# Softmax attention: transposing parts of q and k by DMA from SBUF to SBUF instead of on TensorE

## What was changed

The parts are laid out with q and k apart (side ahead of j), and so are qkv and left. SyncE issues transposing DMAs from parts into one tile qkT, which takes the place of kT and qT: one for K and one for Q of an image in its "prep" window, and one for each half of q once its shift is in. The TensorE transposes, their PSUM banks and the ScalarE copies are gone. TensorE waits on the DMA semaphores ahead of the first peak matmul, the first score, and the score in the middle. The qkv copy on ScalarE now writes a strided output, and the moving operands of the peak and score matmuls are four pieces of 128.

```diff
-S_MISC = {3: ("xlT", "attT"), 4: ("qkv0",), 5: ("qkv1",), 6: ("high",), 7: ("xl4T",), 8: ("route",),
-          9: ("experts0", "experts1"), 10: ("experts2", "experts3"), 11: ("low",), 12: ("k0",), 13: ("k1",), 14: ("q0",),
-          15: ("q1",)}
+S_MISC = {3: ("xlT", "attT"), 4: ("qkv0",), 5: ("qkv1",), 7: ("xl4T",), 8: ("route",),
+          9: ("experts0", "experts1"), 10: ("experts2", "experts3")}
...
-        qkv = sb("qkv", [P, J, QKV])
-        left = sb("left", [P, J, 2 * C])
-        parts = sb("parts", [P, 3, J, 2, H, SLOTS, D], BF16)
-        qT = sb("qT", [P, 3, 2, S], BF16)
-        kT = sb("kT", [P, 3, 2, S], BF16)
+        qkv = sb("qkv", [P, 3, J, C])
+        left = sb("left", [P, 2, J, C])
+        parts = sb("parts", [P, 3, 2, J, H, SLOTS, D], BF16)
+        qkT = sb("qkT", [P, 3, 2, J, 2, P], BF16)
...
+            def turn(slot, side, js, signal):
+                source = parts[:, slot, side, js, :, :, :].rearrange("p j h s d -> p (j h s d)")
+                sp.dma_start_transpose(qkT[:, slot, side, js, :, :].rearrange("p j g t -> p (j g) t"),
+                                       source).then_inc(signal, 16)
+
             def body(win):
+                if "own" in win.on:
+                    sp.wait_ge(shift_made, 2 * win.w + 2)
+                    turn(win.slot("own"), 0, slice(J // 2, J), turned_high)
                 if win.stores:
                     store(win.image("prev") - 1)
+                if "next" in win.on:
+                    sp.wait_ge(shift_made, 2 * win.image("next") + 1)
+                    turn(win.slot("next"), 0, slice(0, J // 2), turned_low)
+                if "prep" in win.on:
+                    q = win.image("prep")
+                    if q == 0:
+                        sp.wait_ge(ones_made, 6)
+                    sp.wait_ge(split_step, 4 * q + 4)
+                    sp.wait_ge(spread_made, 7 * q + 7)
+                    wait(sp, s_made, win.s0)
+                    for side in (1, 0):
+                        turn(win.slot("prep"), side, slice(0, J), turned)
...
-                    take(f"qkv{a}", qkv[:, 4 * a:4 * a + 4, :].rearrange("p j c -> p (j c)"), tile(f"qkv{a}")[:, 0:4 * QKV])
-
-                def copy_turned(name, out):
-                    take(name, out, s16(win.s[name][1]))
-
-                def copy_shifted(name, slot, half):
-                    take(name, qT[:, slot, :, half * HALF:(half + 1) * HALF],
-                         s16(win.s[name][1]).rearrange("p (g q) -> p g q", g=2))
+                    take(f"qkv{a}", qkv[:, :, 4 * a:4 * a + 4, :].rearrange("p k r c -> p r k c"),
+                         tile(f"qkv{a}")[:, 0:4 * QKV].rearrange("p (r k c) -> p r k c", k=3, c=C))
...
-                    pe.matmul(seat(n)[:, :], kT[rows, win.slot("own"), h // 2, kb * P:(kb + 1) * P],
-                              qT[rows, win.slot("own"), h // 2, qc * HALF:(qc + 1) * HALF],
+                    if n == 0:
+                        arrived(turned_low, 16 * (o + 1))
+                    elif n == EXPS // 2:
+                        arrived(turned_high, 16 * (o + 1))
+                    pe.matmul(seat(n)[:, :].rearrange("p (j t) -> p j t", t=P), qkT[rows, win.slot("own"), 1, kb, h // 2, :],
+                              qkT[rows, win.slot("own"), 0, qc * J // 2:(qc + 1) * J // 2, h // 2, :],
...
-                    pe.matmul(free_bank((m, r))[:, :], qT[rows, slot, g, j * P:(j + 1) * P],
-                              kT[rows, slot, g, half * HALF:(half + 1) * HALF], start=True, stop=True).then_inc(k_made, 1)
+                    pe.matmul(free_bank((m, r))[:, :].rearrange("p (j t) -> p j t", t=P), qkT[rows, slot, 0, j, g, :],
+                              qkT[rows, slot, 1, half * J // 2:(half + 1) * J // 2, g, :],
+                              start=True, stop=True).then_inc(k_made, 1)
...
-                            arrived(s_used, win.settled)
+                            arrived(turned, 32 * (nx + 1))
...
-                def turn_parts(name, side, g):
-                    if name == "k0":
-                        pe.wait_ge(split_step, 4 * q + 4)
-                        pe.wait_ge(ones_made, 6)
-                        arrived(spread_made, 7 * q + 7)
-                    bank, slot = seat(name), win.slot("prep")
-                    for j in range(J):
-                        ins = pe.transpose(bank[:, :].bitcast(BF16)[:, j * P:(j + 1) * P],
-                                           parts[:, slot, j, side, 2 * g:2 * g + 2, :, :].rearrange("p h s d -> p (h s d)"),
-                                           ident16[:, :])
-                    ins.then_inc(s_made, 1)
-
-                def turn_shifted(name, i, slot, high):
-                    arrived(shift_made, 2 * i + high + 1)
-                    bank = seat(name)
-                    for g in range(2):
-                        for jj in range(J // 2):
-                            ins = pe.transpose(bank[:, :].bitcast(BF16)[:, g * HALF + jj * P:g * HALF + (jj + 1) * P],
-                                               parts[:, slot, high * J // 2 + jj, 0, 2 * g:2 * g + 2, :, :]
-                                               .rearrange("p h s d -> p (h s d)"), ident16[:, :])
-                    ins.then_inc(s_made, 1)
 
```

More of the change, by code:

```diff
@@ L1604 @@
                FIRST + 2: {1: ("cO",), 5: ("cU",), 8: ("cS0",), 12: ("cS1",)}}
-S_MISC_TOGETHER = {3: ("xlT",), 4: ("qkv0",), 5: ("qkv1",), 11: ("low",), 15: ("k0", "k1", "q0", "q1")}
-FIRST_NEXT = frozenset(("prep", "next"))
-ROLE = {"xlT": "prep", "attT": "prev", "high": "own", "qkv0": "prep", "qkv1": "prep", "low": "next", "xl4T": "prev",
+ROLE = {"xlT": "prep", "attT": "prev", "qkv0": "prep", "qkv1": "prep", "xl4T": "prev",
         "route": "prev", "experts0": "prev", "experts1": "prev", "experts2": "prev", "experts3": "prev",
-        "k0": "prep", "k1": "prep", "q0": "prep", "q1": "prep", "o0": "own", "o1": "prev", "proj": "prev"}
+        "o0": "own", "o1": "prev", "proj": "prev"}
 def roles(w):
@@ L1616, in misc @@
 def misc(table, a, on):
-    if table is S_MISC and on == FIRST_NEXT:
-        table = S_MISC_TOGETHER
     return [name for name in table.get(a, ()) if ROLE[name] in on]
@@ L1814, in softmax_attention_and_router_layer @@
             sem("split_step"), sem("rest_made"), sem("spread_made"), sem("v_made"))
+        turned, turned_low, turned_high = sem("turned"), sem("turned_low"), sem("turned_high")
         peak_step, shift_max, shift_step, shift_made = (
@@ L1847, in image @@
             return ap[i:i + 1, :, :].rearrange("b (j p) c -> p (b j) c", p=P)
-        def s16(bank):
-            return p_s[bank][:, :].bitcast(BF16)
         @block.sync
@@ L1874, in clear @@
                 for u in range(3):
-                    pool.memset(parts[:, u, :, 1, :, SHIFT, 0:3], 1.0).then_inc(ones_made, 1)
+                    pool.memset(parts[:, u, 1, :, :, SHIFT, 0:3], 1.0).then_inc(ones_made, 1)
                     pool.memset(v_pad[:, u, :, :, D:D + 1], 1.0).then_inc(ones_made, 1)
             def both(u, s):
-                return parts[:, u, :, :, :, s, :].rearrange("p j a h d -> p j (a h) d")
+                return parts[:, u, :, :, :, s, :].rearrange("p a j h d -> p (a j h) d")
             def slot(u, s, side):
-                return parts[:, u, :, side, :, s, :]
+                return parts[:, u, side, :, :, s, :]
             def shift_parts(i, u, high):
@@ L1896, in part @@
                 def part(k):
-                    return parts[:, u, js, 0, :, SHIFT, k]
+                    return parts[:, u, 0, js, :, SHIFT, k]
                 pool.wait_ge(shift_max, 2 * i + high + 1)
@@ L1923, in split_first @@
                 q, u = win.image("prep"), win.slot("prep")
-                qk = qkv[:, :, 0:2 * C].rearrange("p j (a d) -> p j a d", d=D)
-                rest = left[:, :, :].rearrange("p j (a d) -> p j a d", d=D)
+                qk = qkv[:, 0:2, :, :].rearrange("p a j (h d) -> p (a j h) d", d=D)
+                rest = left[:, :, :, :].rearrange("p a j (h d) -> p (a j h) d", d=D)
                 pool.wait_ge(split_step, 4 * q + 1)
@@ L1942, in split_second @@
                         pool.tensor_copy(slot(u, s, side), slot(u, 3, side)).then_inc(spread_made, 1)
-                pool.memset(parts[:, u, :, 0, :, SHIFT, 0:3], 0.0).then_inc(spread_made, 1)
+                pool.memset(parts[:, u, 0, :, :, SHIFT, 0:3], 0.0).then_inc(spread_made, 1)
                 wait(pool, summed, 16 * (q - 2))
@@ L1946, in split_second @@
                 pool.tensor_copy(v_pad[:, u, :, :, 0:D],
-                                 qkv[:, :, 2 * C:3 * C].rearrange("p j (h d) -> p j h d", d=D)).then_inc(v_made, 1)
+                                 qkv[:, 2, :, :].rearrange("p j (h d) -> p j h d", d=D)).then_inc(v_made, 1)
             def body(win):
@@ L2032, in copy_misc @@
                         copy_chunks(name, xl4T)
[L2033 to L2036, removed]
                     elif name in ("qkv0", "qkv1"):
```

(15 more changed lines are left out.)

## What the kernel has to compute

```python
qkv = (x @ W_qkv + b_qkv).reshape(b, n, H, D, 3)      # n = 1024, H = 4, D = 8
qkv = jnp.transpose(qkv, (4, 0, 2, 1, 3))
q, k, v = (qkv[0], qkv[1], qkv[2])
scores = jnp.einsum('bhnd,bhmd->bhnm', q, k) * (1.0 / np.float32(np.sqrt(e)))
att = jax.nn.softmax(scores, axis=-1)
out = jnp.einsum('bhnm,bhmd->bhnd', att, v)
out = jnp.transpose(out, (0, 2, 1, 3)).reshape(b, n, e)
return out @ W_proj + b_proj
```

## Where the time went without the edit

| stretch of the slowest core, us | length | TensorE busy | VectorE busy | ScalarE busy | GpSimd busy | granted TensorE clock |
|---|---|---|---|---|---|---|
| whole span | 976.7 | 769.4 | 707.6 | 624.3 | 412.1 | 0.900 |
| 470 to 500 | 30 | 21.41 | 23.97 | 5.14 | 4.72 | 0.60 |
| 500 to 530 | 30 | 27.04 | 23.96 | 3.55 | 5.76 | 0.52 |
| 600 to 652 | 52 | 48.17 | 46.66 | 43.45 | 21.71 | 1.00 |
| 652 to 704 | 52 | 48.10 | 46.61 | 43.45 | 21.70 | 1.00 |
| 905 to 977 | 72 | 46.50 | 17.16 | 40.95 | 16.39 | 0.85 |

### Profiler output for the unedited kernel

One profiled execution on the slowest core, in us unless ns is written; L12 is line 12 of the kernel. 1 busy time (PEld: TensorE's weight loads), 2 busy tenths in 40 slices (PEclk: granted clock), 3 DMA queues, 4 the chain that ended last, 5 costly groups with the idle time before them and its releaser, 6 DMA issues.

```text
span 976.7 us, 20765 instructions; the slowest of 8 cores (965.9 to 976.7 us)
## 1 busy us (share of the span) xinstructions
PE 769.4 (79%) x6076; PEld 328.9 (34%) x6076; DVE 707.6 (72%) x1321; ACT 624.3 (64%) x974; POOL 412.1 (42%) x543
## 2 busy tenths in 40 slices
PE   1339278799888888746689999999998999988973
PEld 1333053254344344335225333333333333322221
DVE  6445455888888875763786888989898999888123
ACT  1233118788888788920203687888888887977861
POOL 7420426677677656612420212343535344313231
PEclk9999568899999999975565899999999999999995
DMA  8600220000000000000000000000000000000000
GB/s 240 200 3 14 46 56 7 6 2 6 7 2 1 2 1 2 1 1 1 1 0 1 2 1 1 1 8 1 7 2 6 2 6 2 2 6 1 7 6 5
DMA packets 28326, 16.36 MB, mean 17 GB/s; under 512 B 22508, under 2 KB 25341, under 8 KB 28221
## 3 DMA queue, kind: packets, MB, share of 16 engines
q1 hardware_dynamic: 27627, 14.99, 6.1%
q10 hardware_dynamic: 594, 0.05, 0.0%
HBM read 12.94 MB, written 2.10 MB: 15 GB/s over the span
## 4 chain that ended last, share of the span: by engine, by line
PE 34%; DVE 8%; issue 5%; ACT 3%; POOL 1%; DVEq 0%; POOLq 0%; ACTq 0%
PE d_p_o L2113 10%; PE d_p_s L2098 7%; PE d_p_k L2125 7%; DVE d_peaks L2297 6%; ACT d_wt L1989 2%; PE d_p_s L2214 2%; PE d_p_s L2172 1%; PE d_p_s L2086 1%; PE d_p_s L2162 1%; PE d_p_s L2153 1%; POOL d_rstd L1916 1%; PE d_p_k L820 1%; PE d_p_k L2147 1%; PE d_p_s L2182 1%; ACT d_answers L1985 0%
## 5 line engine op out<-in xcount | busy, mean ns | idle before, releaser
L2297 DVE TENSOR_REDUCE d_peaks<-d_p_k 128x1 f32<-128x512 f32 x512 | 323.0, 682 | 37.3 <-PE d_p_k L2125 34.7
L1989 ACT ACTIVATE d_wt<-d_p_s 128x512 f32<-128x512 f32 x512 | 277.1, 612 | 57.8 <-PE d_p_s L2098 56.7
L2125 PE MATMUL d_p_k<-d_kT,d_qT 64*128 64x512 bf16 x512 | 177.4, 408 | 28.3 <-DVE d_peaks L2297 23.6
L2098 PE MATMUL d_p_s<-d_qT,d_kT 64*128 64x512 bf16 x512 | 164.2, 386 | 1.1
L1108 ACT ACTIVATE b_wt<-b_sq 128x2048 f32<-128x2048 f32 (+3 forms) x96 | 140.0, 1481 | 8.7 <-PE b_p_o L1190 8.5
L2113 PE MATMUL d_p_o<-d_wt,d_v_pad 128*32 128x512 f32 x1024 | 137.9, 611 | 3.9 <-ACT d_o_sb L1994 3.3
L1016 POOL TENSOR_TENSOR b_sq<-b_sq 128x1024 f32<-128x1024 f32 (+1 forms) x64 | 109.9, 1738 | 53.0 <-DVE b_sq L1355 52.9
L1092 ACT ACTIVATE b_sq<-b_p_s 128x1024 f32<-128x1024 f32 (+2 forms) x128 | 95.5, 758 | 43.6 <-PE b_p_s L1177 41.4
L1190 PE MATMUL b_p_o<-b_wt,b_v_pad 128*32 128x512 f32 (+3 forms) x768 | 88.2, 534 | 0.4 <-ACT b_wt L1108 0.4
L1355 DVE TENSOR_TENSOR b_sq<-b_p_s,bc_tri 128x1024 f32<-128x1024 f32 (+1 forms) x64 | 68.4, 1086 | 26.2 <-PE b_p_s L1177 25.6
L2098 PEld LDWEIGHTS d_p_s<-d_qT,d_kT 64*128 64x128 bf16 x512 | 39.7, 93 | 136.8 <-issue 125.7
(11 more groups left out here) (308 smaller groups left out, 1199.1 us busy)
## 6 DMA issues: line engine op xcount, KB each, us to landing
a_w<-in_L_conv_W SPq DMA_DIRECT2D x16, 512.0 KB, 13.4
a_xt<-in_x SPq DMA_DIRECT2D x4, 256.0 KB, 5.1
t<-a_rows SPq DMA_DIRECT2D x4, 256.0 KB, 2.9
b_x_in<-t SPq DMA_DIRECT2D x8, 128.0 KB, 2.4
out<-d_result SPq DMA_DIRECT2D x8, 128.0 KB, 2.3
bc_hankel<-in_pos_ext SPq DMA_DIRECT2D x1, 512.0 KB, 12.3
bias_whole<-in_b_late SPq DMA_DIRECT2D x1, 456.0 KB, 3.6
bias_whole<-in_b_silu SPq DMA_DIRECT2D x1, 288.0 KB, 11.2
```

The lines of the kernel that those rows point to most:

```text
L1989: act.activation(wt[:, n % RING, :], tile(n)[:, :], ACT.Exp, scale=SCALE).then_inc(s_used, 1)
L2098: pe.matmul(seat(n)[:, :], kT[rows, win.slot("own"), h // 2, kb * P:(kb + 1) * P], qT[rows, win.slot("own"), h // 2, qc * HALF:(qc + 1) * ...
L2125: pe.matmul(free_bank((m, r))[:, :], qT[rows, slot, g, j * P:(j + 1) * P], kT[rows, slot, g, half * HALF:(half + 1) * HALF], start=True, s ...
L2297: dve.tensor_reduce(peaks[:, m, r:r + 1], bank((m, r))[:, :], X, ALU.max).then_inc(k_used, 1)
```

## A guess before measuring

VectorE's 64 reductions, 43.6 us an image, were taken as the floor, with idle time where TensorE's peak matmuls come late. 974.6 - 21 (5 x 3 + 4 x 1.5) + 4 = 958 us, range 940 to 990.

## Timing with the edit

The kernel needs nearly the same time, 0.46% less.

The kernel after takes 971.44 us (median of 13 runs) against 975.37 us (13 runs of the kernel before, beside them): a ratio of 0.9954, 95% interval 0.9938 to 0.9971. The ratio compares fast runs alone and leaves out three runs of the kernel after (979.96 to 1,009.53 us) in which the cores of one die had a lower granted clock, so it stands for 4.5 us where the medians differ by 3.9. The gain is 4.5 us; 17 us were forecast.

What follows compares the result with a forecast made beforehand.

Steps and rivals of the forecast that it cites:

- 17 us were forecast: Whole kernel: gain expected in going from 974.6 to 958 us, chance of faster 0.64.
- five full windows: Middle of the softmax stage: VectorE wins some 3 us of idle time in each, 5 x 3 us in the sum.
- four thinner ones: Windows round the full ones in the softmax stage: about 1.5 us won in each, 4 x 1.5 us.
- 4 us lost at the start of the stage: Start: the transfer of image 0 has nothing to hide behind; 4 us taken off the gain, an estimate.
- The step that failed: Full windows: transposes stand between peak matmuls, so without them VectorE wins most of 3.7 us idle an image, some 3 us.
- their 3.7 us: TensorE, each image: 48 transposes at 77 ns each, 3.7 us, which the change takes off the engine.
- The transfers hide: Softmax windows: 1.25 MB an image lands in 10.5 us, against 26 us of room, an estimated 22 for K and Q.
- my price: DMA transfers: 34 ns of one engine per 256 B piece; 4,900 pieces on 16 engines take 10.5 us.
- The slow path named as the other side: Transfers at a quarter rate, 42 us against 26: about seven windows wait some 16 us each, about 1,065 us; slower 0.28.
- the room: Softmax stage, last low-half shift part to next window: 26 us for transfers to land, an estimated 22 for K and Q.

## Looking back

### Why the prediction was wrong in size and right in direction

The softmax stage goes image by image: a window is the time from one image to the next, and a full one has the layer norm and q, k, v of one image, the query maxima of a second, the scores of a third and the router of a fourth at work at once. The forecast was 958 us: 3 us less in each of five full windows and 6 us less in all in four thinner ones round them, with 4 us lost at the start of the stage. Measured: 971.44 us against 975.37, a ratio of 0.9954, which is 4.5 us faster. The way of the change was right; the mechanism in the full windows, which carried 15 of the 17 us, was not.

- **The step that failed** is that VectorE would win back most of its 3.7 us of idle time an image once the transposes left TensorE. It won 0.1 us: a full window takes 52.8 us before and 52.7 after. VectorE's idle time does end with a peak matmul (one that computes the scores whose maxima VectorE takes), but the transposes are not what makes that matmul late. In the last part of the image they fill a wait that TensorE has anyway for a free peak bank, a PSUM bank that VectorE has read out. The timeline of the kernel before, core 7, where transposes stand:

```profile
684.82 0.62 PE L2172 MATMUL d_p_s<-dc_ident,d_parts 128*128 128x128 bf16 x8
...
685.20 2.48 DVE L2297 TENSOR_REDUCE d_peaks<-d_p_k 128x1 f32<-128x512 f32 x4
...
686.03 0.37 PE L2125 MATMUL d_p_k<-d_kT,d_qT 64*128 64x512 bf16 x1 [0.26 <-DVE d_peaks L2297]
...
686.45 1.06 PE L2113 MATMUL d_p_o<-d_wt,d_v_pad 128*32 128x512 f32 x8
...
687.98 2.48 DVE L2297 TENSOR_REDUCE d_peaks<-d_p_k 128x1 f32<-128x512 f32 x4 [0.31 <-PE d_p_k L2125]
...
687.99 0.62 PE L2172 MATMUL d_p_s<-dc_ident,d_parts 128*128 128x128 bf16 x8
```

and of the kernel after, core 1, the same place:

```profile
677.12 2.48 DVE L2269 TENSOR_REDUCE d_peaks<-d_p_k 128x1 f32<-128x512 f32 x4
...
677.95 0.37 PE L2126 MATMUL d_p_k<-d_qkT 64*128 64x512 bf16 x1 [0.67 <-DVE d_peaks L2269]
...
678.38 1.07 PE L2114 MATMUL d_p_o<-d_wt,d_v_pad 128*32 128x512 f32 x8
...
679.90 2.48 DVE L2269 TENSOR_REDUCE d_peaks<-d_p_k 128x1 f32<-128x512 f32 x4 [0.30 <-PE d_p_k L2126]
```

  A loop closes over four reductions: VectorE frees a bank, TensorE fills it, multiplies with V for 1.07 us while only three peak banks hold work, and VectorE has a hole of 0.3 us until the next peak. The eight transposes (0.62 us) stand ahead of the wait for the bank. Without them that wait grows (0.26 to 0.67 us here, 6.3 to 20.2 us in 200 us) and the hole stays (0.31, 0.30). That the number of banks counts was shown with four peak banks and three for the scores in the kernel after: the window ahead of the router's first image fell from 51.4 to 47.5 us, while the full ones grew to 54.1 us and more, and the kernel took 978.92 us. That the same loop paces the full windows is read from these timelines; no run gave them a fourth peak bank without taking one from the scores. VectorE's part in the pace was shown by maxima taken over half the columns, 418 in place of 682 ns each: a full window of the kernel after fell from 52.7 to 47.9 us. With the same halved maxima in the kernel before it took 48.8 us, so even then the transposes cost 0.9 of their 3.7 us.
- **The main cause of the 4.5 us** is one stretch ahead of the first scores, in which image 0 has its maxima computed and image 1 is prepared. It is one of the thinner windows, which I had priced at 1.5 us each. TensorE's granted clock is 0.50 there, the lower level. In the kernel before, 32 transposes of image 1 stood in a row for 3.19 us on core 2 (3.18 to 3.57 us on the eight cores) with VectorE dry, and 8 more of image 0 took 1.03 us: the stretch fell from 31.7 to 27.5 us, by 4.2 us. With DMA transposes in the two windows ahead of the scores alone, and all later ones back on TensorE and ScalarE, the stretch stayed at 27.5 us and the softmax stage took 515.5 us, the same as with DMA everywhere, against 520.0 before. With the 32 transposes spread over the stretch in the kernel before it fell only to 31.2 us on six of eight cores. All windows from the first scores on gave 1.1 us together (366.4 to 365.3), 0.5 us of it in the first of them; the other thinner ones gave 0.2 us or less.
- **The transfers hide**, as forecast. I took 34 ns of one engine for each piece of 256 B; the 50,176 more packets took (0.125 x 969.6 - 0.061 x 976.7) x 16 / 50,176 = 20 ns each, about 7.7 us an image on 16 engines in place of 13.3 at my price (6,272 packets an image). The slow path named as the other side, a quarter of the rate and 1,065 us, did not come. With all but one block left out of each transfer from the fourth image on the full windows stayed at 52.7 us. The Trainium skill, page "Advanced Engine Details and Errata", section "X-Bar Transpose (TRN2)", expects 350 to 400 GB/s; here (27.57 - 14.99) MB in 61.6 us of 16 engines' time are 204 GB/s, and the measurement decides. Either rate fits the room.
- **The start cost nothing** where I took 4 us off: 50.1 us before, 49.9 after. The 4 us priced the transfer and gave nothing for what it replaces. On core 2 of the kernel before, 5.1 us pass from image 0's first transpose to its first peak matmul (463.73 to 468.86 us), by way of the copies to kT and qT; in the kernel after, 6.0 us pass from the issue of its transfers to that matmul (465.25 to 471.22).
- **A cost in the tail**, the stretch behind the last maxima, wasn't forecast: 71.8 to 72.7 us in the median of the cores. On some cores TensorE falls to the half clock for some 3 us right after the last peaks. Windows view, core 2 (slice, length, busy us of TensorE, its weight loads, VectorE, ScalarE and GpSimd, granted clock, DMA share, GB/s); the kernel before first:

```profile
898.00:900.00 2.00, 0.79 (x9) 0.19 (x8) 0.00 (x0) 2.00 (x5) 0.07 (x1) 1.00 0.23 37
900.00:902.00 2.00, 2.00 (x20) 0.77 (x16) 0.30 (x2) 1.24 (x4) 0.00 (x0) 1.00 0.00 0
```

```profile
894.00:896.00 2.00, 0.64 (x6) 0.28 (x9) 0.00 (x0) 2.00 (x6) 0.27 (x1) 1.00 0.21 49
896.00:898.00 2.00, 2.00 (x12) 0.49 (x5) 0.00 (x0) 0.72 (x3) 0.00 (x0) 0.62 0.78 148
898.00:900.00 2.00, 2.00 (x14) 0.63 (x12) 0.55 (x2) 1.50 (x4) 0.00 (x0) 0.53 0.04 8
```

  The clock fell there on 3 of 8 cores of the kernel before and on 7 of 8 of the kernel after, in one profiled execution of each; the cores without the fall are 0.8 to 1.1 us shorter in the tail, in the mean. The other kernels part the same way. Where the late transposes were on TensorE it fell on 2 of 8 cores (DMA ahead of the first scores alone), 4 of 8 (the kernel before with image 1's transposes spread) and 2 of 8 (the kernel before with halved reductions); where they were on DMA, on 7 of 8 (all but one block left out of each late transfer) and 8 of 8 (the kernel after with halved reductions). With four peak banks, where the work stands in another order there, it fell on none. So with three peak banks the fall comes more often where the TensorE transposes are gone, and it is not due to the bytes that the transfers move. By what path it comes about is not settled: in the kernel before no transpose stands in these microseconds (on core 2 the nearest are at 879.40 and 909.77 us), and TensorE had the same work and waits up to there on core 0, where the clock fell, as on core 2, where it did not. The Trainium skill says on its page "TensorE: Matmul & The Clock Gate", in Part 1, that the clock is set by how busy the engine has recently been. That the fall comes right behind a slice in which TensorE was busy 0.64 of 2 us agrees, though in the kernel before 0.79 of 2 us was not followed by one.

### What to carry to other kernels

Idle time that a profile puts down to an engine is not always won by taking work off that engine: look at what the engine itself waits for right beside that work. Where it waits for the very engine to be relieved (here 0.26 us for a peak bank beside the transposes), the work fills a wait and is free or nearly so, and removing it turns into a longer wait. Look instead for the stretches in which the same work stands in a row with its consumer dry, at a low clock above all: the one such stretch here gave 4.2 us of a net 4.5.

### What the runs showed that was not expected

- A piece of 256 B of a transposing transfer from SBUF to SBUF took 20 ns of one DMA engine, less than the 34 ns mean of the queue before; on core 2 transfers of 256 and 512 KB landed 2.7 to 5.7 us after issue (median 3.6).
- Cores of one execution part in TensorE's clock at two places. At the start of the tail it fell on 11 of 32 cores in the four kernels with the late transposes on TensorE, and on 22 of 24 in the three kernels with them on DMA and three peak banks. In the stretch of image 1, with the transposes spread out, core 2 had the full clock for a while and took 28.8 us, another took 28.6, the other six 31.2.
- Cutting each of VectorE's 64 reductions an image from 682 to 418 ns, 17 us an image, brought only 4.8 us an image in the kernel after; the rest became waits, of VectorE for TensorE above all (40.9 us in 140).
